# Fewer items, steps and rounds of counts in an edge-blocked graph attention kernel, with a short last block

**Trace summary.** The page is one execution under the profiler, slowest core; times in us unless marked ns, Lnnn a source line. Parts: engine busy times, 40 slices in busy tenths (PEclk is TensorE's granted clock), DMA queues, the critical chain, the costliest instruction groups (busy, mean ns, idle before and its releaser), DMA issues. The chain is left out here.

```text
span 1807.2 us, 33910 instructions
## 1 busy us (share of the span) xinstructions
PE 1328.3 (73%) x9910; PEld 1076.4 (60%) x9917; DVE 1486.8 (82%) x3361; ACT 858.2 (47%) x1704; POOL 1027.6 (57%) x1124
## 2 busy tenths in 40 slices
PE   2354526787887787887877777777777777688987
PEld 1122215666666666666666666666666664278977
DVE  6467755799999999999899999999999978845555
ACT  3765643454445545544455554445555443213540
POOL 1164347777777777777777777777777730000000
PEclk9687865699989999999899999999999978989989
DMA  4265566655566566565656566666666642900000
GB/s 106 13 238 209 240 264 172 176 172 172 173 176 173 176 174 177 172 175 169 175 165 176 173 177 174 176 177 173 181 180 175 176 97 96 371 1 2 2 2 19
DMA packets 95725, 279.91 MB, mean 155 GB/s; under 512 B 33626, under 2 KB 37695, under 8 KB 90870
## 3 DMA queue, kind: packets, MB, share of 16 engines
q0 software_dynamic: 56640, 165.84, 34.3%
q1 hardware_dynamic: 34786, 110.86, 16.2%
q10 hardware_dynamic: 4128, 1.05, 0.4%
HBM read 192.96 MB, written 84.71 MB: 154 GB/s over the span
## 5 line engine op out<-in xcount | busy, mean ns | idle before, releaser
L863 POOL DMA_INDIRECT att_ring<-message_table,l_msg_col x864 | 931.8, 1078 | 277.5 <-issue 260.3
L896 PE MATMUL att_part<-att_val,att_oh 128*128 128x265 f32 x1728 | 500.4, 438 | 184.6 <-ACT att_oh L1008 145.6
L896 PEld LDWEIGHTS att_part<-att_val,att_oh 128*128 128x128 f32 x1728 | 345.8, 210 | 278.8 <-ACT att_oh L1008 197.9
L961 ACT CAST att_windows<-att_cnt 128x500 f32 x405 | 232.5, 574 | 581.7 <-PE att_cnt L916 571.0
L886 PE MATMUL att_xd<-l_node,att_ohT 128*128 x1728 | 249.0, 289 | 32.3 <-issue 26.5
L1083 DVE TENSOR_TENSOR att_val<-att_ring,att_ex 128x1056 f32<-128x1056 f32 x216 | 269.7, 1249 | 0.9
L886 PEld LDWEIGHTS att_xd<-l_node,att_ohT 128*128 128x128 f32 x1728 | 221.7, 201 | 40.3 <-issue 40.1
L916 PE MATMUL att_cnt<-att_cell_h,att_lane_h 128*128 128x100 bf16 x1620 | 221.3, 268 | 0.0
L1072 DVE TENSOR_TENSOR g_sums<-g_sums,att_part 128x265 f32 x432 | 183.2, 424 | 39.9 <-PE att_part L896 26.8
L916 PEld LDWEIGHTS att_cnt<-att_cell_h,att_lane_h 128*128 128x128 bf16 x1620 | 145.5, 116 | 34.6 <-issue 9.4
L1008 ACT CAST att_oh<-att_oh 128x512 f32<-128x512 bf16 x216 | 142.8, 662 | 11.1 <-PE att_part L896 11.1
(11 more groups left out here) (354 smaller groups left out, 1808.2 us busy)
## 6 DMA issues: line engine op xcount, KB each, us to landing
matrix<-att_windows SPq DMA_DIRECT2D x81, 525.0 KB
message_table<-tab_row SPq DMA_DIRECT2D x25, 1476.0 KB, 6.1
tail_matrix<-matrix SPq DMA_DIRECT2D x8, 1950.0 KB, 17.2
att_ring<-message_table,l_msg_col POOLq DMA_INDIRECT x864, 3.5
tail_matrix<-matrix SPq DMA_DIRECT2D x2, 1975.0 KB, 27.6
att_brk<-breaks SPq DMA_DIRECT2D x27, 64.5 KB
rows<-prep_f SPq DMA_DIRECT2D x2, 816.0 KB
prep_w<-in_L_gnn_rel_weight ACTq DMA_DIRECT2D x2, 512.0 KB, 6.9
```

The lines of the kernel that those rows point to most:

```text
L863: pool.indirect_dma_start(out=ring[:, t % RING, j, :], out_offset=None, in_=g.msg_dram[:, :], in_offset=bass.IndirectOffsetOnAxis(ap=g.msg ...
L896: m = pe.matmul(part[j][:, 0:OUTC], oh32[:, p % 2, 2 * j + h, :], val[:, p % 2, 2 * j + h, :], start=(h == 0), stop=(h == 1))
L961: act.copy(windows[:, bass.ds(at, BANKW)], cnt[r % 2][:, 0:BANKW]).then_inc(evacuated, 1)
```

**Timings so far.**

| | before |
|---|---|
| time, median of 3 runs | 1801.71 us (1795.4 to 1806.41) |
| the profiled execution | 1809.14 us, span 1807.2 us |
| VectorE busy | 1486.8 us (82%) |
| TensorE matmul busy | 1328.3 us (73%) |
| GpSimd busy | 1027.6 us (57%) |
| ScalarE busy | 858.2 us (47%) |
| VectorE busy from 600 to 1000 us | 377.4 of 400 us |
| GpSimd busy from 600 to 1000 us | 306.6 of 400 us |
| TensorE matmul busy from 600 to 1000 us | 319.0 of 400 us |

**Computes.**

```python
msg_h = exp_map_zero(h_src_t @ rel_weight[etype])        # 4 heads of 64, one of 8 relations
diff_t = log_map_zero(mobius_add(h[src], -h[dst]))
score = leaky_relu(einsum('ed,ehd->eh', diff_t, attn_vec[etype]))
ex = exp(score - segment_max(score, dst)[dst])
alpha = ex / segment_sum(ex, dst)[dst]
w = alpha * lam(msg_h)
h_new = exp_map_zero(mean_over_heads(log_map_zero(project(
    segment_sum(w * msg_h, dst) / segment_sum(w, dst)))))
```

**Modification.** The items of the attention are laid out as 107 x 4 in place of 108 x 4, so that there are 428 items, 856 columns and 214 steps, where there were 432, 864 and 216. 856 columns are 26 blocks of 32 and one of 24, with 6 steps. The counting items are laid out as 100 x 16 in place of 108 x 15: 1600 items in 400 rounds, where there were 1620 in 405. The tile list of the counts is padded with zeros to 27 x 60 entries. A block's breaks are loaded by four transfers, one per head, where one transfer repeated them for the four heads.

```diff
-PI, PC = 108, 4
+PI, PC = 107, 4
-BLOCKS = COLS // BLOCK
+BLOCKS = -(-COLS // BLOCK)
-CI, CC = 108, 15
+CI, CC = 100, 16
-PER = ROUNDS // BLOCKS
+PER = -(-ROUNDS // BLOCKS)
-LOADS = 5 * 16
+LOADS = 8 * 16
...
+            sp.dma_start(g.tile1_dram[BACK + CITEMS:].rearrange("(a n) -> a n", a=1), none[:, 0:BLOCKS * PER * STEP - CITEMS]).then_inc(tiles_stored, 16)
...
-            sp.wait_ge(tiles_stored, 48)
+            sp.wait_ge(tiles_stored, 64)
...
-    return range(t * PER // BS, (t + 1) * PER // BS) if 0 <= t < STEPS else range(0)
+    return range(t * PER // BS, min((t + 1) * PER // BS, ROUNDS)) if 0 <= t < STEPS else range(0)
...
-                cols = slice(b * BLOCK, (b + 1) * BLOCK)
-                src = bass.AP(g.brk_dram.tensor, b * BLOCK * P, [[0, H], [P, BLOCK], [1, P + 1]])
-                sp.dma_start(brk[:, k, :], src).then_inc(block_loaded, 16)
+                n = min(BLOCK, COLS - b * BLOCK)
+                cols = slice(b * BLOCK, b * BLOCK + n)
+                for h in range(H):
+                    sp.dma_start(brk[h * BLOCK:h * BLOCK + n, k, :], bass.AP(g.brk_dram.tensor, b * BLOCK * P, [[P, n], [1, P + 1]])).then_inc(block_loaded, 16)
...
-                for k in range(PER // FLUSH):
+                for k in range(min(PER // FLUSH, FLUSHES - b * (PER // FLUSH))):
...
-                dve.wait_ge(products, 2 * BS * (b + 1))
-                dve.wait_ge(qd_ready, BS * (b + 1))
+                dve.wait_ge(products, 2 * min(BS * (b + 1), STEPS))
+                dve.wait_ge(qd_ready, min(BS * (b + 1), STEPS))
```

More of the change, by code:

```diff
@@ L59 @@
 assert CITEMS >= -(-E // P) + WINS - 1 and EP - E >= P
-assert COLS % BLOCK == 0 and ROUNDS % BLOCKS == 0 and ROUNDS % FLUSH == 0 and PER % FLUSH == 0
+assert ROUNDS <= STEPS * PER // BS and ROUNDS % FLUSH == 0 and PER % FLUSH == 0
 NODE = D + 1 + R * H
@@ L825, in load_block @@
                 k = b % 2
-                cols = slice(b * BLOCK, (b + 1) * BLOCK)
-                src = bass.AP(g.brk_dram.tensor, b * BLOCK * P, [[0, H], [P, BLOCK], [1, P + 1]])
-                sp.dma_start(brk[:, k, :], src).then_inc(block_loaded, 16)
+                n = min(BLOCK, COLS - b * BLOCK)
+                cols = slice(b * BLOCK, b * BLOCK + n)
+                for h in range(H):
+                    sp.dma_start(brk[h * BLOCK:h * BLOCK + n, k, :], bass.AP(g.brk_dram.tensor, b * BLOCK * P, [[P, n], [1, P + 1]])).then_inc(block_loaded, 16)
                 for d in range(2):
[L830 to L833, removed]
+                    sp.dma_start(some[:, k, d, :, 1 - d:n - d],
+                                 g.some_dram[d:d + 1, b * BLOCK + d:b * BLOCK + d + n - 1].unsqueeze(1).to_broadcast(
+                                     [1, H, n - 1])).then_inc(block_loaded, 16)
+                sp.dma_start(ends[:, k, :, 0:n], g.some_dram[:, cols].rearrange("(a d) c -> a d c", a=1)).then_inc(block_loaded, 16)
                 sp.dma_start(tab[:, k, :], g.tab_dram[b:b + 1, :]).then_inc(block_loaded, 16)
@@ L1714, in build @@
     g.matrix_dram = dram("matrix", [P, WINS - 1 + SPAN, CELLS], F16)
-    g.tile0_dram, g.tile1_dram = dram("tiles0", [ITEMS], I32), dram("tiles1", [1 + FLUSH * STEP + CITEMS], I32)
+    g.tile0_dram, g.tile1_dram = dram("tiles0", [ITEMS], I32), dram("tiles1", [1 + FLUSH * STEP + BLOCKS * PER * STEP], I32)
     with Scope(nc, "g") as s:
```

**After the run.** Slower: a run takes 4.5% more time than it did.

| | before | after |
|---|---|---|
| time, median of 6 runs | 1798.59 us (1795.37 to 1813.16) | 1881.29 us (1875.39 to 1888.75) |
| ratio, 95% interval | | 1.0448 [1.042, 1.0477] |
| span of the profiled execution | 1807.2 us | 1874.1 us |
| first gather of the attention stage | 263.8 us | 353.0 us |
| first memset of the later layers | 1524.8 us | 1591.2 us |

The change made the kernel 4.5% slower, where 0.6% faster was forecast. One slow execution of the kernel before, 2383.88 us, was among those timed with the experiments and is left out of every figure.

What follows compares the result with a forecast made beforehand. VectorE was taken to set the pace of the attention stage, busy 377 of 400 us. The terms summed as 7.6 + 4.3 - 1.1 = 10.8 us less, 1801.7 - 10.8 = 1791 us, range 1783 to 1799 us.

Steps and rivals of the forecast that it cites:

- one Sign pass: On ScalarE, for which VectorE waits: counting windows in 16 columns for 15 adds one pass and its read, 1.1 us.
- more issues of the breaks' transfers: On SyncE: three more issues of 0.65 us, 1.9 us per block; only the first block's may show, taken as 0.
- two steps taken out at the end of the attention stage: Steps 214 and 215 lose gathers, products, one-hots and counts: 13.04 us together becomes 5.4 us, giving back 7.6 us.
- 4.3 us of drain: End of the attention stage: the drain ends two steps that only weigh and add earlier, 4.3 us less.
- A step of the drain: End of the attention stage: a step that only weighs and adds earlier steps takes 2.16 us.
- late block loads: Rival: SyncE's longer chain of issues delays each block's loads, 26 x 1.9 = 49 us, ending near 1840 us; slower by over 1%: 0.05.

**Why the prediction was wrong.**

The forecast was 1791 us, 10.8 us less than before, in a range of 1783 to 1799 us; measured were 1881.29 us, 82.7 us more than the kernel before.

**The main cause, which the prediction missed.** The change makes the items 107 x 4 in place of 108 x 4. 107 is prime, and transfers of 107 rows ran at a DMA share of 0.06, which is one of the 16 DMA engines, and at 26 GB/s, where the stretch with the kernel before's loads of keys has a share of 0.58 and 214 GB/s. In the stage that builds the table of messages, the keys' store, three loads of keys of 428 KB each, and the stores of the breaks and of one tile list all have 107 rows. The stores of the message table queued behind them, ScalarE waited 62.2 us for a buffer at one stretch, and the attention stage's first gather started at 353.0 us in place of 263.8 us. With those transfers cut into 96 and 11 rows, and all else of the change kept, the kernel took 1793.11 us: 88.2 us less than the changed kernel. With the three loads of keys of the kernel before cut into 107 rows and 1 row, and nothing else changed, it took 1850.32 us where the kernel before, timed with it, took 1802.97 us: 47.4 us more. With 106 and 2 rows it took 1822.52 us, at a share of 0.12.

The Trainium skill, DMA: Bandwidth & Descriptors, section Why a DMA increments its semaphore by 16 and not by 1, says that a copy goes over the largest number of engines up to 16 that divides both sides' slowest dimension, and names 127 partitions as a case for one engine. By that rule 107 rows get 1, 106 get 2, 108 get 12 and 96 get 16; the shares of 0.06 and 0.12 agree for the first two. The engines of the other two can't be counted here: the loads of 108 rows show as a share of 0.58 and those of 96 and 11 rows as 0.85, in stretches that hold other transfers or pauses as well.

**The failed step.** In the forecast's list of what the change adds stood one Sign pass and more issues of the breaks' transfers; the change from 108 to 107 rows was priced at nothing. What the runs showed in its place is 88.2 us, the difference that cutting those transfers made. The forecast read the change only in the stages whose work it alters, and did not ask which transfers have the row count in their shape. The code of the kernel before has that row count in these transfers, and its trace has their issues.

**Steps that held.** The two steps taken out at the end of the attention stage were priced at 7.6 us plus 4.3 us of drain, 11.9 us; the stretch from the reduction of step 213 to the later layers fell from 59.3 to 46.8 us, 12.4 us, and to 47.2 us with the slow transfers cut. In the two kernels that have all 216 steps and only their loads of keys cut, the same stretch takes 57.7 and 57.8 us, so the gain is 10.5 to 12.4 us, by which execution one takes. A step of the drain still takes 2.16 us (1580.60 to 1582.76 us). The forecast had one Sign pass of 1.1 us in front: the passes went from 15 to 16 at the same 948 ns; with the counting half of the change alone (100 x 16 items) the first gather came 2.2 us later and the time was 0.9986 of before [0.9956, 1.0015]. The sum of 10.8 us agrees with what is measured once the slow transfers are cut: 1802.97 to 1793.11 us, 9.9 us less, ratio 0.9945 [0.9916, 0.9974]. The interval reaches from about 5 to 15 us, so that the two agree to within 1 us is in part luck.

**The rival that the forecast named, late block loads.** It had 49 us for loads of breaks that come too late because of SyncE's longer issues. It did not happen: the kernel with the cut transfers has all 108 of these issues and is the faster one. The issues of a block were also priced too high, at 1.9 us more than before: four at a median of 0.43 us take 1.7 us, where one took 0.65 us, which is 1.1 us more.

**What stays open.** In single executions the stretch from the first gather to the reduction of step 213 took 10.3 us less after the change than before (1191.4 for 1201.7 us). The medians, which leave 9.9 us for the whole change without its slow transfers, have no room for all of it beside the 12.4 us at the end and the 2.9 us lost in front. Executions differ by much of it: the same stretch takes 1200.9 and 1194.8 us in the two kernels with 216 steps in which only the loads of keys were cut, and 1191.5 us in the changed kernel with its transfers cut. Whether the 3.3 us between 1194.8 and 1191.5 us belong to the change was not tested. Nor were GpSimd's four gathers of 107 rows tried alone; the changed kernel with SyncE's transfers cut still has them, and its first gather of the attention stage starts at 266.7 us, where it starts at 266.0 us with the counting half alone, which has none.

**What to carry to other kernels.**

When a change alters a tile's row count, list every transfer whose outermost dimension follows from it, and factor the number: 107, a prime, ran at the share of a single DMA engine here, 26 GB/s, and the stores issued behind it waited. Where the work wants such a count, cut the transfer into a multiple of 16 rows and a small rest; here 96 and 11 rows took 0.74 us of issue per load in place of 0.37 us and saved 88 us. In the profile a DMA share of 0.06 (1 of 16) or 0.12 (2 of 16) with idle engines is the sign to look for.

**What the hardware showed that was not expected.**

- Slow transfers also hold the queue that issues them: of the three loads of keys, issued one after the other, the third took 17.52 us to issue on SyncE, where it took 0.37 us before.
- GpSimd's indirect gathers take longer too with 107 rows, in GpSimd's own time. Four gathers of 107 rows in the kernel after, beside 16 of 100 rows:

```profile
L537 POOL DMA_INDIRECT tab_g<-rows,l0t_row_int x4: 2282/2298/2487, 77.3 to 86.5; - x4
...
L542 POOL DMA_INDIRECT tab_g<-rows,l0t_row_int x16: 1007/1019/1092, 98.7 to 156.9; - x16
```

In the kernel before, the four have 108 rows:

```profile
L536 POOL DMA_INDIRECT tab_g<-rows,l0t_row_int x4: 1000/1006/1184, 76.4 to 81.7; - x4
```

What makes the 107 rows slower on GpSimd was not tested.
